# Projection weights in eight pieces behind the first rows, and the second transposes one piece later in TensorE's order

## What was changed

In stages a and c the projection weights are loaded in eight pieces, each with a semaphore, after the first tile's rows have been issued; the first tile's matmuls wait for their piece. The set-up block of stage c goes. In stage a, all due numbers from the second transposes on are 5 higher (one piece is 38 / 8 = 4.75), but for those of the row loads, the first router layer and the second norm.

```diff
-                sp.dma_start(wqkv[:, :, :], dram["wqkv"].rearrange("(c p) n -> p c n", p=P)).then_inc(su["w"], 16)
                 load_router(sp, b, dram, su["w"])
...
                         sp.dma_start(b.x[:, t % U, :], x_dram[rows, :]).then_inc(loaded[t % U], 16)
+                        if t == 0:
+                            for c in range(DC):
+                                sp.dma_start(wqkv[:, c, :], dram["wqkv"][c * P:(c + 1) * P, :]).then_inc(chunk[c], 16)
                         yield 26
...
-                        yield 74
+                        yield 79
                         sp.wait_ge(sm["vcopy"], t + 1)
...
-                        yield 92
+                        yield 97
                         sp.wait_ge(sm["low"], t + 1)
...   TensorE, stage a
                         yield from ffn_tensor(nc, pe, t, sm, b, 1)
-                        yield 31
+                        yield 36
                         transpose8(nc, pe, t, sm["h"], t + 1, b, b.ffn_bank(t), sm["hT"])
                         for c in range(DC):
-                            yield 35 + c * A_PERIOD / DC
+                            yield 40 + c * A_PERIOD / DC
...
+                            if t == 0:
+                                pe.wait_ge(chunk[c], 16)
...
-                        yield 81     (q and k transposes)
+                        yield 86
-                        yield 85     (moments)
+                        yield 90
-                        yield 96     (y)
+                        yield 101
...   ScalarE, stage a
-                        yield 33     (second xT copy)
+                        yield 38
-                        yield 79     (v copy)
+                        yield 84
-                        yield 83     (qkT copies)
+                        yield 88
-                        yield 90     (middle)
+                        yield 95
...   GpSimd, stage a
-                        yield 80
+                        yield 85
-                        yield 106
+                        yield 111
...   VectorE, stage a
-                        yield 75     (rotary)
+                        yield 80
-                        yield 87     (left)
+                        yield 92
-                        yield 92     (low, moments)
+                        yield 97
-                        yield 98     (statistics chain)
+                        yield 103
...   stage c
-                sp.dma_start(wo[:, :, :], dram["wo"].rearrange("(c p) n -> p c n", p=P)).then_inc(su["w"], 16)
-                load_router(sp, b, dram, su["w"])
-                sp.wait_ge(su["w"], 4 * 16)
...
                         sp.dma_start(b.x[:, t % U, :], dram["x1"][rows, :]).then_inc(loaded[t % U], 16)
+                        if t == 0:
+                            for c in range(DC):
+                                sp.dma_start(wo[:, c, :], dram["wo"][c * P:(c + 1) * P, :]).then_inc(chunk[c], 16)
+                            load_router(sp, b, dram, sm["router"])
...
+                            if t == 0:
+                                pe.wait_ge(chunk[c], 16)
                             for j in range(2):
...
+                        if t == 0:
+                            pe.wait_ge(sm["router"], 3 * 16)
                         yield from ffn_tensor(nc, pe, t, sm, b, 33)
```

More of the change, by code:

```diff
@@ L293, in _ @@
                 sp.dma_start(b.tab[:, :, :], dram["tab"].rearrange("(t p) c -> p t c", p=P)).then_inc(su["w"], 16)
-                sp.wait_ge(su["w"], 8 * 16)
+                sp.wait_ge(su["w"], 7 * 16)
             @block.vector
@@ L306, in _ @@
                 nc.vector.memset(k1[:, :, :, :], 1.0).then_inc(su["fill"], 1)
-                dve.wait_ge(su["w"], 8 * 16)
+                dve.wait_ge(su["w"], 7 * 16)
                 nc.vector.tensor_copy(b.eye16[:, :], b.eye[:, :])
@@ L315, in phase_a @@
             loaded = [ctx2.enter_context(nc.semaphore(f"a_load{t}")) for t in range(U)]
+            chunk = [ctx2.enter_context(nc.semaphore(f"a_chunk{c}")) for c in range(DC)]
             angles = [ctx2.enter_context(nc.semaphore(f"a_angles{t}")) for t in range(U)]
@@ L368, in tile @@
                         last.then_inc(sm["qkv"], 1)
-                        yield 81
+                        yield 86
                         pe.wait_ge(sm["rot"], t + 1)
@@ L377, in tile @@
                         last.then_inc(sm["qkT"], 1)
-                        yield 85
+                        yield 90
                         pe.wait_ge(sm["kk"], t + 1)
@@ L386, in tile @@
                         last.then_inc(sm["mom"], 1)
-                        yield 96
+                        yield 101
                         pe.wait_ge(sm["momcopy"], REP * (t + 1))
@@ L403, in tile @@
                         yield from ffn_scalar(nc, act, t, sm, b, 1)
-                        yield 33
+                        yield 38
                         act.wait_ge(sm["hT"], t + 1)
@@ L407, in tile @@
                         copy_xT(nc, t, b, b.ffn_bank(t), sm["hTcopy"])
-                        yield 79
+                        yield 84
                         act.wait_ge(sm["qkv"], t + 1)
@@ L413, in tile @@
                                              ACT.Copy).then_inc(sm["vcopy"], 1)
-                        yield 83
+                        yield 88
                         act.wait_ge(sm["qkT"], t + 1)
@@ L421, in tile @@
                                                  b.psum[:, qkv_bank(t) + j, 0:w * P], ACT.Copy).then_inc(sm["high"], 1)
-                        yield 90
+                        yield 95
                         act.wait_ge(sm["left"], t + 1)
@@ L476, in tile @@
                                                 ALU.subtract, ALU.mult).then_inc(sm["h"], 1)
-                        yield 75
+                        yield 80
                         dve.wait_ge(angles[t % U], 32 * (t // U + 1))
@@ L494, in tile @@
                                                 ALU.add).then_inc(sm["rot"], 1)
-                        yield 87
+                        yield 92
                         dve.wait_ge(sm["high"], 3 * t + 3)
@@ L513, in tile @@
                             nc.vector.tensor_copy(moments16[q, t % U, :, r, :], moments[q, t % U, :, :]).then_inc(sm["momcopy"], 1)
-                        yield 98
+                        yield 103
                         dve.wait_ge(sm["y"], t + 1)
@@ L545, in _ @@
                     staggered(tile, A_PERIOD)
-            clear(nc, [*sm.values(), *loaded, *angles])
+            clear(nc, [*sm.values(), *loaded, *angles, *chunk])
 def phase_c(nc, b, dram, out):
@@ L555, in phase_c @@
         wo = sb("wo", [P, DC, D])
[L556 to L559, removed]
-                sp.dma_start(wo[:, :, :], dram["wo"].rearrange("(c p) n -> p c n", p=P)).then_inc(su["w"], 16)
-                load_router(sp, b, dram, su["w"])
-                sp.wait_ge(su["w"], 4 * 16)
         with ExitStack() as ctx2:
-            sm = semaphores(nc, ctx2, FFN_SEMS + "aT aTcopy proj xsum", "c")
+            sm = semaphores(nc, ctx2, FFN_SEMS + "aT aTcopy proj xsum router", "c")
+            chunk = [ctx2.enter_context(nc.semaphore(f"c_chunk{c}")) for c in range(DC)]
             loaded = [ctx2.enter_context(nc.semaphore(f"c_load{t}")) for t in range(U)]
@@ L638, in _ @@
                     staggered(tile, C_PERIOD)
-            clear(nc, [*sm.values(), *loaded])
+            clear(nc, [*sm.values(), *loaded, *chunk])
 PLACE = [(g, i) for g in range(HKV) for i in (range(TILES) if g % 2 == 0 else range(TILES - 1, -1, -1))]
```

## The program it belongs to

```python
def ffn(x):                      # x is already layer-normed
    scores = softmax(x @ router_weight.T + router_bias)      # 64 experts
    topk_w, topk_idx = top_k(scores, 8)
    w_dense = zeros.at[rows, topk_idx].add(topk_w)
    return x * topk_w.sum(-1, keepdims=True) + w_dense @ expert_bias
def attn(x):
    q, k, v = x @ Wq.T, x @ Wk.T, x @ Wv.T                   # 32 / 8 / 8 heads of 32
    qr, kr = apply_rope(q), apply_rope(k)
    keep the 205 largest of each causal row of qr @ kr.T, softmax of scores / sqrt(32)
    return (softmax @ v) @ Wo.T
x = x + 0.5 * ffn(layernorm(x))
x = x + attn(layernorm(x))
x = x + 0.5 * ffn(layernorm(x))
```

## Where the time went without the edit

| what | value |
|---|---|
| median of 3 runs | 4497.68 us |
| the profiled execution | 4494.27 us |
| its span | 4492.4 us |
| mean granted TensorE clock | 0.873 |
| busy: PE / DVE / ACT / POOL | 76% / 71% / 60% / 44% |
| issue of the weight load of stage a, of its first rows | 0.72 us, 22.50 us |
| issue of the weight load of stage c, of its first rows | 4104.20 us, 4119.72 us |
| first and last second-norm transposes of stage a | 50.63 us, 648.91 us |
| statistics chain of one tile on VectorE (L519 to L540) | 315.88 to 322.06 us |
| granted clock 200 to 400 us, 400 to 640 us, 4130 to 4492 us | 0.86, 0.87, 0.97 |

### Its profile

The page is one execution under the profiler, slowest core; times in us unless marked ns, Lnnn a source line. Parts: engine busy times, 40 slices in busy tenths (PEclk is TensorE's granted clock), DMA queues, the critical chain, the costliest instruction groups (busy, mean ns, idle before and its releaser), DMA issues. The chain is left out here.

```text
span 4492.4 us, 55609 instructions
## 1 busy us (share of the span) xinstructions
PE 3420.3 (76%) x15624; PEld 1589.6 (35%) x15864; DVE 3192.9 (71%) x6121; ACT 2687.5 (60%) x4577; POOL 1996.8 (44%) x5916
## 2 busy tenths in 40 slices
PE   5888883678768767787886668888767788885998
PEld 3444441333333323333332323333323333332444
DVE  3565555888888658888885788888658888882333
ACT  1111113788668657886875778888657888782111
POOL 0211113555345656543565655556655555572000
PEclk9888886889889878898997788999878899997999
DMA  2111112000010010000100100010010000002121
GB/s 97 51 59 58 50 55 47 15 12 9 6 19 12 17 30 12 12 9 6 22 15 20 25 12 9 9 19 12 19 28 12 12 9 9 9 17 74 71 75 52
DMA packets 221531, 123.99 MB, mean 28 GB/s; under 512 B 187940, under 2 KB 206628, under 8 KB 221092
## 3 DMA queue, kind: packets, MB, share of 16 engines
q1 hardware_dynamic: 221092, 119.36, 9.5%
HBM read 76.28 MB, written 42.99 MB: 27 GB/s over the span
## 5 line engine op out<-in xcount | busy, mean ns | idle before, releaser
L892 PE MATMUL banks<-pT,v_sb 128*65 128x512 f32 x2176 | 1183.3, 628 | 37.5 <-ACT oT L996 36.2
L981 ACT ACTIVATE pT<-banks 128x512 f32<-128x512 f32 x1088 | 637.2, 592 | 649.5 <-PE banks L864 643.6
L840 PE MATMUL banks<-k_sb,q_sb 128*128 128x512 bf16 (+3 forms) x1188 | 477.5, 402 | 329.4 <-DVE sc L1145 296.3
L1168 DVE MAX8 near<-keys 128x8 f32<-128x256 f32 (+14 forms) x480 | 653.4, 1361 | 16.5
L972 ACT ACTIVATE junk<-sc,t_all 128x256 fp8e4<-128x256 f32 (+14 forms) x480 | 599.2, 1249 | 33.3 <-DVE sc L1145 31.5
L972 ACT ACTIVATE junk<-sc,tiny 128x256 fp8e4<-128x256 f32 (+14 forms) x480 | 595.5, 1246 | 36.2 <-DVE sc L1153 35.8
L972 ACT ACTIVATE junk<-sc,tt 128x256 fp8e4<-128x256 f32 (+14 forms) x480 | 598.4, 1247 | 1.9 <-POOL tt L1037 1.2
L842 PE MATMUL banks<-k_sb,q_sb 96*128 96x512 bf16 (+3 forms) x1280 | 505.1, 405 | 76.3 <-DVE sc L1145 70.5
L1145 DVE TENSOR_SCALAR_CACHE_REDUCE sc<-banks 128x1024 f32<-128x1024 f32 (+7 forms) x512 | 501.2, 980 | 55.5 <-PE banks L845 30.6
L1153 DVE TENSOR_SCALAR sc<-sc,tt 128x256 f32<-128x256 f32 (+14 forms) x480 | 360.5, 814 | 236.5 <-POOL tt L1058 236.1
L858 PE MATMUL banks<-q_sb,k_sb 128*128 128x512 bf16 x940 | 383.9, 408 | 128.9 <-DVE fb L1322 113.3
(11 more groups left out here) (248 smaller groups left out, 5353.8 us busy)
## 6 DMA issues: line engine op xcount, KB each, us to landing
q_sb<-scratch_qk SPq DMA_DIRECT2D x896, 32.0 KB, 1.9
scratch_qk<-parts SPq DMA_DIRECT2D x16, 960.0 KB, 3.7
a_x<-in_x SPq DMA_DIRECT2D x16, 512.0 KB, 4.2
scratch_x<-a_x SPq DMA_DIRECT2D x16, 512.0 KB, 2.9
scratch_attn<-o_sb SPq DMA_DIRECT2D x128, 64.0 KB, 1.6
c_xn<-scratch_attn SPq DMA_DIRECT2D x16, 512.0 KB, 3.6
c_x<-scratch_x SPq DMA_DIRECT2D x16, 512.0 KB, 4.5
out<-c_x SPq DMA_DIRECT2D x16, 512.0 KB, 2.6
```

The source lines that it names most:

```text
L840: nc.tensor.matmul(r_slot(n)[:, j:j + wj], q_sb[:, p % QS, 0, h, :], k_sb[:, group[p] % 2, 0, col:col + wj], start=True, stop=False)
L892: nc.tensor.matmul(psum[0:VP, 6, :], v_sb[:, group[p] % 2, kb, :], pT[:, n % PTS, :], start=(kb == 0), stop=(kb == blocks[p] - 1)).then_in ...
L981: nc.scalar.activation(pT[:, tn % PTS, :], psum[:, 4 + n % 2, :], ACT.Exp, scale=SCALE)\
L1168: v.max(near[:, h, :], z).then_inc(sm["key"], 1)
```

## Forecast, written ahead of the run

Where the change acts, TensorE was taken to bound the kernel, running dry once per first-stage tile. From 4497.7 us, 116 for the tiles, 16 and 15 for the two starts were subtracted: about 4350 us, range 4322 to 4395.

## On the chip

Change in run time: -3.2%.

The changed kernel takes 4350.99 us (median of 4 runs, 4347.84 to 4353.35) against 4495.03 us of the kernel before (median of 4, 4485.24 to 4498.23): ratio 0.9683, 95% interval 0.9665 to 0.97. The profiled execution took 4352.74 us with a span of 4351.0 us; the mean granted clock rose from 0.873 to 0.888.

A forecast was written before the change was run, and what follows sets the result against it.

The forecast's parts named there:

- The wait for the norm: First stage, TensorE ahead of the second norm's transposes, each tile from 2 on: 4.27 us shrinks to near 0.8 us.
- the 0.98 us wait ahead of the router matmuls: First stage, TensorE: the transposes of q and k fill this wait, counted as 1 us per tile.
- The clock: First stage, behind the norm's wait: the short wait keeps the clock, returning 0.9 us on transposes, some 2 on matmuls.
- the gain per tile: First stage, 40.5 us per tile before: 3.5 + 1 + 0.9 + 2 or a little more, estimated 8.3 us, times 14: 116 us.
- The starts: First and last stage, rows loaded ahead of most or all projection weights: work starts 16 us and 15 us earlier.
- the pieces arrive in time: First and last stage: the weight pieces arrive no later than the matmuls want them.
- The rival: First stage: VectorE's order delays the next tile's first norm, a second 4 us wait; about 4550 us, slower 0.02.

## Review

### Why the prediction was right, and where a term was off

The forecast was 4350 us (range 4322 to 4395); measured were 4350.99. So close a hit is partly luck: the gain was forecast at 147 us and measured at 144 (4495.0 - 4351.0). The first stage's tiles gained 8 us less than forecast. Hiding this were the kernel before, 2.7 us quicker than the 4497.7 that the forecast started from, and 3.7 us of scatter in the attention stage.

**Main cause.** In the first stage TensorE waited 4.27 us per tile for the second layer norm and lost its clock in that wait. The norm needs the residual sum on VectorE, and ahead of that sum, in VectorE's order, stood a statistics chain of 6.2 us that the norm doesn't need. The change moves it from there to between the norm's statistics and the norm. That single move, made alone in the kernel before, brought it from 4488.8 to 4412.2 us (34.93 instead of 40.48 us per tile); undone alone in the changed kernel, it cost 84 us (4434.7 against 4351.0 us). The whole change brought a tile to 32.72 us, 7.76 us less, over 13 tiles 101.0 us, with 6.6 us more in the tiles before and behind them.

**The wait for the norm**, forecast at about 0.8 us: 0.87 us. Right. The sum over both engines' lists, done from durations of the trace before, gave it; either move made alone left a longer wait, 1.28 and 4.29 us.

**What each move does.** The forecast named the move on VectorE together with the piece on TensorE (six projection matmuls, 2.7 us, put ahead of the second norm's transposes) and gave no shares. With the move on VectorE alone the wait is 1.28 us; with the new order on TensorE alone it is 4.29 us, since the chain waited for y, TensorE's product of the moments, which now came behind that piece, and the norm waited for the chain. The piece is worth 0.4 us of wait, and only beside the other move. The rest of the new TensorE order fills the 0.98 us wait ahead of the router matmuls, as forecast, and brings back the clock that was lost behind it, which the forecast didn't price: with the new order on TensorE alone a tile took 38.38 us, 2.1 us less than before.

**The clock.** That the short wait would not cost the clock held in 8 of 13 tiles. The transposes behind it took 1.09 us in all of them, against 1.97 before, but in 5 tiles the clock fell right behind them. That the idle time was what cost most of the clock is shown by a kernel in which nothing came earlier and the wait was filled with extra matmuls: 4448.6 against 4488.8 us, 3.0 us per tile. The Trainium skill's page "TensorE: Matmul & The Clock Gate", section "Part 1: The HAM clock gate (the "warmup" mystery)", says that the default state is the throttled one and that activity releases it; this trace agrees, with a granted clock of 0.50 behind the 4.27 us wait and 0.99 later in the same tile:

```profile
327.90:331.00 3.10, 1.96 (x8) 1.55 (x8) 3.06 (x4) 1.11 (x3) 1.38 (x5) 0.50 0.00 0
331.00:339.20 8.20, 8.17 (x14) 3.56 (x15) 3.47 (x5) 0.26 (x1) 3.75 (x11) 0.65 0.05 16
339.20:347.00 7.80, 6.82 (x50) 5.15 (x48) 1.49 (x1) 4.86 (x9) 0.00 (x0) 0.99 0.01 2
```

(The kernel before; stretch, length, busy time of the engines, granted clock, DMA share, GB/s.)

The kernel before lost its clock at a second place as well, behind the 0.98 us wait ahead of the router matmuls, in 6 of the 13 tiles. One of them (the granted clock from 265.60 to 268.00 us was 0.50; at full clock the last row takes 5.42 us):

```profile
263.05 2.00 PE L133 MATMUL banks<-a_router,a_xT 128*128 128x64 f32 x16 [0.98 <-ACT a_xT L170]
...
265.59 8.49 PE L365 MATMUL banks<-wqkv,a_xT 128*128 128x512 f32 x12
```

**The term that was mis-sized**: the gain per tile, forecast at 8.3 us times 14, 116 us. Measured were 7.76 us for 13 tiles and 6.6 us for both ends, 107.6 us. Of the 7.76 us, 3.40 are the shorter wait, 0.98 the other wait, and the remaining 3.4 the clock, which the forecast had put at 2.9 us "or a little more" and rounded up to 3.8 in the sum. By the rows of the 13 tiles these 3.4 us are about 0.9 on the transposes (1.97 to 1.09), 1.6 on the 12 matmuls behind them (a mean of 7.70 to 6.07) and 1.0 on those behind the router matmuls, a part that the forecast didn't name. So of the 2.9 us that it did name, behind the norm's wait, 2.5 came. It assumed the clock never falls in the new order. It still does in 5 of the 13 tiles: 12 matmuls took 7.11 us at 138.88 and 5.42 us at 172.64, and the mean tile, 32.72 us, lies 0.64 us above the tile at full clock (104.53 to 136.61, 32.08 us).

**The starts**, the rows of the first and of the last stage asked for ahead of the projection weights, forecast at 16 + 15 us: 14.7 + 15.8 us by the traces. With the loads alone changed the kernel took 4462.1 against 4488.8 us, 27 us less. Right. The Trainium skill's page "DMA: Bandwidth & Descriptors", section "Queues, rings and completion order", says that each DMA engine consumes descriptors in ring order; the trace agrees in that rows issued at 7.59 us, ahead of the weights, were in use at 11.08, while the weight pieces issued behind them took 5.0 to 14.3 us to land. The kernel before doesn't test this: the forecast called its rows queued behind the weights, but the program held them back until the weights had landed, issued them at 22.50 us and used them at 25.77, as soon after the issue (3.3 us) as in the changed kernel (3.5). That the pieces arrive in time also held: no wait for them in either stage. They matter in the last stage alone; with one load there, its projection started 7.3 us later against the transposes, and the kernel took 4364.0 us.

**The rival**, a second wait for the next tile's first norm, did not come: in the changed kernel these transposes (1.04 us at 177.89 us) have no wait.

### What to carry to other kernels

When TensorE waits for a chain on another engine, write down both engines' lists from the matmul that feeds the chain to the one that needs it, and look first for work on the other engine that stands in the chain without belonging to it; putting a piece of TensorE's own work ahead of the wait left it at 4.29 us while that chain stood there. Price such a wait with the clock behind it: 4.27 us of idle time cost about 3 us more, and a wait of 0.98 us still cost 1 us more on the mean of the tiles. Issue the first rows ahead of the weights, and cut the weights into pieces where the first matmul comes sooner than the whole load.

### What the runs showed of the hardware that was not expected

The clock also falls without a long wait. In the changed kernel the waits ahead of two tiles' projection matmuls are equal, 0.88 us and then 1.17 or 1.18 us, yet the clock stays in one and falls in the other (stretch, length, busy time of the engines, granted clock, DMA share, GB/s):

```profile
234.50:236.70 2.20, 1.09 (x8) 0.86 (x8) 2.17 (x4) 1.06 (x2) 1.77 (x7) 1.00 0.00 0
236.70:242.10 5.40, 5.32 (x13) 2.40 (x14) 4.23 (x5) 0.41 (x2) 3.15 (x10) 1.00 0.07 24
266.58:268.80 2.22, 1.09 (x8) 0.86 (x8) 2.19 (x4) 1.09 (x2) 1.79 (x7) 1.00 0.00 0
268.80:270.80 2.00, 1.95 (x3) 0.92 (x4) 1.99 (x3) 0.00 (x0) 1.34 (x5) 0.50 0.00 0
```

Such a fall costs 1.7 us (7.11 against 5.42 us). What decides it was not tried and stays open.

The length of the norm's wait alone doesn't set the mean clock of the 13 tiles either. The kernels differ also in the 0.98 us wait ahead of the router matmuls; behind it the clock fell in 6, 4 and 3 of the 13 tiles (the kernel before, the filled wait, the move on VectorE alone), and in none where the wait was gone. Without that wait the mean granted clock was 0.98 (norm's wait 0.87 us) and 0.90 (4.29 us, the new order on TensorE alone). With it, it was 0.96 (0.84 us, the filled wait), 0.95 (1.28 us, the move on VectorE alone) and 0.86 (4.27 us, the kernel before).
